# A vision tower on one core: the expert stage begun inside the last steps of the attention stage

### Which function is being tuned?

```python
h = _L0_tok_ref(x, ...)                                  # patches -> (64, 196, 192)
h = h + _L0_attn_ref(_layernorm(h), ...)                 # 12 heads, q and k normed, softmax, projection
h = h + _L0_ffn_ref(_layernorm(h), ...)

def _L0_ffn_ref(x, Wg, W1, b1, W2, b2):
    scores = softmax(mean(x, axis=1) @ Wg.T)             # one gate for each image, E = 3
    sel = argmax(scores)                                 # one expert for each image
    y = gelu(x @ W1[sel] + b1[sel]) @ W2[sel] + b2[sel]  # 192 -> 768 -> 192
    return y * scores[sel]
```

### What does the change do?

- The gate is computed twice: in the drain for the images 0 to 60 (`EARLY = B - 3`), and once more, for all 64, in steps 2 to 5 of the second stage, of which the last three entries are kept.
- The second stage's buffers start behind the first stage's weights, over the memory of the pixels and patches, which the first stage leaves first, and end within it (`after_pixels`).
- The output of even images goes to bank 3 and X (bank 5), of odd images to Y (bank 6) and W (bank 4); before, to banks 3 and 4, and 5 and 6.
- The loads of the first normed images and of the first h1 are issued within the drain (`load_first`), experts 1 and 2 are loaded and split at other places of the drain, and the first image's expert is copied and its first product, gelu and halves come before the last image's y2 is transposed.
- All engines have a new order for the last six steps; of the reordering the diff below shows only the end.
- Six steps of the second stage are written out ahead of its loop, before two.

```diff
+        after_weights = used[0]
         own_x = [take(128, CB * G) for _ in range(2)]
         opp_x = [take(128, CB, OPP, OPP) for _ in range(2)]
         row_sum = take(128, CB, SIDE, OPP)
         xcat = [take(128, CB, G) for _ in range(4)]
         xsq = take(128, CB, G)
+        after_pixels = used[0]
...
-        used[0] = after_shared
+        used[0] = after_weights
...
+        y_bank = ((bank[3], X), (Y, W))
+        EARLY = B - 3
+        GATE_STEPS = 10
...
-            step(Image(engine, 0, 0), True)
-            step(Image(engine, 1, 1), True)
-            with engine.Fori(0, TURNS_2) as turn:
-                for n in range(2, 6):
+            for n in range(6):
+                step(Image(engine, n, n % 4), True)
+            with engine.Fori(0, TURNS_2 - 1) as turn:
+                for n in range(6, 10):
                     step(Image(engine, engine.snap(turn * 4 + n), n % 4), True)
...
+            def load_first():
+
+                for s in range(2):
+                    sp.wait_ge(h1_saved[s], 16 * (B // 2 - 6))
+                    sp.wait_ge(y2_saved[s], 48 * (B // 2 - 6))
+                sp.wait_ge(patch_ready[1], B)
+                sp.wait_ge(square_sums_ready, B)
+                zero = Image(sp, 0, 0)
+                for d in range(2):
+                    load_normed(zero, d)
+                    load_h1(zero, d)
+                load_normed(zero, 2)
+
             last = Image(sp, B - 1, (B - 1) % 4)
             save_y2(last, -7)
             save_h1(last, -7)
             save_y2(last, -6)
             save_h1(last, -6)
             save_h1(last, -5)
+            load_first()
+            save_y2(last, -5)
+            load_expert(1)
             save_h1(last, -4)
-            save_y2(last, -5)
             save_y2(last, -4)
             save_h1(last, -3)
-            load_expert(1)
+            save_y2(last, -3)
+            load_expert(2)
             save_h1(last, -2)
-            save_y2(last, -3)
+            save_h1(last, -1)
             save_y2(last, -2)
-            load_expert(2)
-            save_h1(last, -1)
             save_y2(last, -1)
             save_h1(last, 0)
             save_y2(last, 0)
@@ -462,35 +503,6 @@
             for s in range(2):
                 sp.wait_ge(h1_saved[s], 16 * (B // 2))
                 sp.wait_ge(y2_saved[s], 48 * (B // 2))
-
-            sp.wait_ge(y2T_high, B)
-            sp.wait_ge(o_ready[2], B)
...
+            def gate_exps(turn):
+
+                act.wait_ge(gate_step, GATE_STEPS * turn + 3)
+                n = (EARLY, B)[turn]
+                act.activation(g_exp[0:n], g_sub[0:n], ACT.Exp).then_inc(gate_exp, 1)
...
             exps(last, 0, 10)
+            gate_exps(0)
             exps(last, 0, 11)
+            expert_high(2)
+            high_a(last, 0)
             norm_h1(last, -1)
-            high_a(last, 0)
             high_y2(last, -1)
-            expert_high(2)
             norm_h1(last, 0)
+            hidden_part(zero, 0, 0)
+            hidden_part(zero, 0, 1)
+            hidden_part(zero, 0, 2)
             high_y2(last, 0)
-
-
-            act.wait_ge(gate_step, 3)
-            act.activation(g_exp, g_sub, ACT.Exp).then_inc(gate_exp, 1)
...
+            def gate_shift(turn):
+
+                n = (EARLY, B)[turn]
+                dve.wait_ge(logits_ready, turn + 1)
+                gate_do(dve.tensor_scalar(g_logit[0:n], Z[0:n, 0:E], 1.0 / (G * S_ACT), None, ALU.mult))
+                gate_do(dve.tensor_reduce(g_max[0:n], g_logit[0:n], AX_X, ALU.max))
+                gate_do(dve.tensor_scalar(g_sub[0:n], g_logit[0:n], g_max[0:n, 0:1], None, ALU.subtract))
+
+            def gate_choice(turn):
+
+                n = (EARLY, B)[turn]
+                gate_do(dve.tensor_scalar(g_is[0:n], g_sub[0:n], 0.0, None, ALU.is_ge))
+                for k in range(2):
+                    gate_do(dve.tensor_scalar(g_not[0:n, k:k + 1], g_is[0:n, k:k + 1], -1.0, float(k + 1), ALU.mult, ALU.add))
+                gate_do(dve.tensor_tensor(g_pair[0:n, 1:2], g_not[0:n, 0:1], g_not[0:n, 1:2], ALU.mult))
+
+            def gate_weight(turn):
+
+                n = (EARLY, B)[turn]
+                dve.wait_ge(gate_exp, turn + 1)
+                gate_do(dve.tensor_reduce(g_sum[0:n], g_exp[0:n], AX_X, ALU.add))
+                gate_do(dve.reciprocal(g_pair[0:n, 0:1], g_sum[0:n]))
+                dve.tensor_copy(g_wide[0:n], g_pair[0:n].unsqueeze(2).to_broadcast([n, 2, T])).then_inc(gate_wide, 1)
+
+            def gate_known(turn):
+
+                a, n = ((0, EARLY), (EARLY, B))[turn]
+                dve.wait_ge(gate_ready, turn + 1)
+                gate_do(dve.tensor_copy(gate[:, a:n], Z[0:T, B + a:B + n]))
+                dve.tensor_copy(expert[:, a:n], Z[0:1, 2 * B + a:2 * B + n]).then_inc(expert_known, 1)
+                dve.wait_ge(expert_known, turn + 1)
...
             turn_a(last, -1)
-            low_y2(last, -2)
-            expert_low(1, 0)
+            gate_shift(0)
             residual(last, -1)
+            gate_choice(0)
+            turn_o(last, 0, 0)
             stats_h1(last, -1)
-            turn_o(last, 0, 0)
-            expert_low(1, 1)
             turn_o(last, 0, 1)
+            gate_weight(0)
             turn_o(last, 0, 2)
             norm_attn(last, 0)
+            gate_known(0)
             low_a(last, 0)
+            expert_low(2, 0)
             turn_a(last, 0)
             low_y2(last, -1)
+            expert_low(2, 1)
             residual(last, 0)
             stats_h1(last, 0)
-            expert_low(2, 0)
-            expert_low(2, 1)
+            experts_done()
+            choose(zero, 0)
+            choose(zero, 1)
+            low_hidden_part(zero, 0, 0)
+            low_hidden_part(zero, 0, 1)
+            low_hidden_part(zero, 0, 2)
             low_y2(last, 0)
...
+                if im.stands_at(2):
+                    gate_shift(1)
+                    gate_choice(1)
+                if im.stands_at(3):
+                    gate_weight(1)
+                if im.stands_at(5):
+                    gate_known(1)
...
+            def gate_logits(turn):
+
+                pe.wait_ge(later_weights_in, LATER_WEIGHTS * 16)
+                pe.wait_ge(y2T_high, (EARLY, B)[turn])
+                wait(pe, expert_known, turn)
+                pe.wait_ge(q_ready[1], B)
+                n = (EARLY, B)[turn]
+                for k in range(NKC):
+                    last = pe.matmul(Z[0:n, 0:E], gate_sum[k * TAIL:128, k, 0:n], gate_w[k * TAIL:128, k],
+                                     start=(k == 0), stop=(k == NKC - 1))
+                last.then_inc(logits_ready, 1)
+
+            def gate_spread(turn):
+
+                pe.wait_ge(gate_wide, turn + 1)
+                n = (EARLY, B)[turn]
+                for k in range(2):
+                    last = pe.matmul(Z[0:T, (k + 1) * B:(k + 1) * B + n], g_wide[0:n, k], ident[0:n, 0:n], start=True, stop=True)
+                last.then_inc(gate_ready, 1)
+
+            def first_product(im, d, m):
+                s, s_x = im.slot(d), im.slot(d, 4)
+                n = im.index + d
+                if m == 0:
+                    wait(pe, w1_chosen, im.upto(d))
+                    if isinstance(n, int):
+                        wait(pe, x2_in[s_x], 32 * (n // 4 + 1))
+                    else:
+                        pe.wait_ge(x2_in[s_x], pe.snap((n - s_x) * 8 + 32))
+
+                wait(pe, hid_act[m], im.upto(d - 1))
+                if im.stands_at(-d):
+                    for pair in (4, 5):
+                        pe.wait_ge(prob_ready[pair], B)
+                    for g in range(3):
+                        pe.wait_ge(o_out[g], B)
+                for c in range(2):
+                    f = (2 * m + c) * 128
+                    last = model_product(bank[m][:, c * G:(c + 1) * G],
+                                         lambda a, b, k, rows: w1_sel[s][rows, b, k, f:f + 128],
+                                         lambda a, b, k, rows: x2[s_x][rows, k, a], 0, B1_LOW + 1)
+                last.then_inc(hid_ready[m], 1)
...
+                    wait(pe, y_read, im.upto(-2))
+                    if im.stands_at(0):
+                        pe.wait_ge(v_ready, B)
+                    if im.stands_at(1):
+                        pe.wait_ge(y2T_split, B)
+                for c in range(2):
+                    for j in range(2):
+                        for n, (a, b) in enumerate(((0, 0), (0, 1), (1, 0))):
+                            last = pe.matmul(y_bank[s][j][0:T, 0:D],
...
-            turn_y2(last, -2)
+            scores(last, 0, 1)
+            gate_logits(0)
             project_mm(last, -1)
-            scores(last, 0, 1)
+            scores(last, 0, 2)
             weigh(last, 0, 0)
-            scores(last, 0, 2)
             weigh(last, 0, 1)
             weigh(last, 0, 2)
+            gate_spread(0)
             turn_y2(last, -1)
             project_mm(last, 0)
+            first_product(zero, 0, 0)
```

(211 more changed lines are left out.)

525 lines of the change are left out of this document (160 added, 365 removed).

### What did one profiled run look like?

How to read it: one execution, slowest core, us unless ns; L and a number is a source line. 1 busy time by engine, 2 the same in 40 slices (tenths; PEclk the granted TensorE clock), 3 DMA queues, 4 the chain that set the end, 5 groups by cost and what they waited for, 6 DMA issues and landing times.

```text
span 1404.6 us, 44796 instructions
## 1 busy us (share of the span) xinstructions
PE 1311.6 (93%) x14888; PEld 1109.6 (79%) x14888; DVE 1149.2 (82%) x3391; ACT 1032.0 (73%) x2383; POOL 853.8 (61%) x914
## 2 busy tenths in 40 slices
PE   4878999999999999999999999998749999999998
PEld 3666777777777777877777777777549999999998
DVE  3677888888888888888888888889757777777776
ACT  1557888888888888888888888897735555555554
POOL 5979989889889888899898898974110000000000
PEclk9889999999999999999999999999759999999999
DMA  4344433423333333233333333310232333233232
GB/s 155 112 141 131 129 102 99 135 95 106 127 99 116 113 99 132 97 101 133 97 111 121 99 127 101 101 59 26 66 89 81 84 85 91 81 88 89 82 89 74
DMA packets 76575, 142.66 MB, mean 102 GB/s; under 512 B 10887, under 2 KB 59241, under 8 KB 76491
## 3 DMA queue, kind: packets, MB, share of 16 engines
q1 hardware_dynamic: 76524, 142.02, 32.4%
HBM read 109.86 MB, written 32.11 MB: 101 GB/s over the span
## 4 chain that ended last, share of the span: by engine, by line
PE 78%; DVE 8%; issue 3%; ACT 2%; POOL 2%; DMA 0%; DVEq 0%; SPq 0%; POOLq 0%; ACTq 0%
PE bank L1901 22%; PE bank L1931 14%; PE bank L2301 14%; PE bank L2031 10%; PE bank L1993 5%; PE bank L2045 5%; PE bank L2011 4%; PE bank L1954 3%; ACT arena L783 1%; PE bank L2058 1%; DVE bank L1330 1%; PE bank L1942 1%; DVE arena L1407 1%; DVE bank L1298 1%; DVE arena L1414 1%
## 5 line engine op out<-in xcount | busy, mean ns | idle before, releaser
L1901 PE MATMUL bank<-arena 128*128 128x196 f16 (+3 forms) x3200 | 384.7, 268 | 7.0 <-DMA arena<-y_scratch 3.4
L802 ACT ACTIVATE arena<-bank 98x392 f32<-98x392 f32 x768 | 339.2, 499 | 57.7 <-PE bank L2011 57.7
L1901 PEld LDWEIGHTS bank<-arena 128*128 128x128 f16 (+2 forms) x3200 | 298.1, 110 | 67.2 <-issue 42.3
L1931 PE MATMUL bank<-arena 128*98 128x193 f32 x1536 | 281.4, 332 | 28.1 <-ACT arena L783 21.6
L1931 PEld LDWEIGHTS bank<-arena 128*98 128x98 f32 x1536 | 244.0, 166 | 40.6 <-issue 39.7
L2301 PE MATMUL bank<-arena 128*98 128x192 f16 x2304 | 221.0, 246 | 0.0
L2301 PEld LDWEIGHTS bank<-arena 128*98 128x98 f16 x2304 | 198.8, 124 | 0.0
L546 POOL TENSOR_TENSOR arena<-arena 128x1260 f32<-128x1260 f32 x64 | 184.4, 2881 | 14.2 <-DMA arena<-in_own 14.2
L2031 PE MATMUL bank<-arena 98*32 98x196 f32 x3072 | 171.9, 342 | 7.0 <-DVE arena L1382 4.7
L1135 ACT ACTIVATE arena<-arena 128x392 f16<-128x392 f32 x192 | 101.8, 530 | 103.9 <-PE bank L2301 103.8
L565 POOL TENSOR_TENSOR arena<-arena 128x1176 f32<-128x1176 f32 x64 | 173.4, 2709 | 0.1
(11 more groups left out here) (119 smaller groups left out, 2193.1 us busy)
## 6 DMA issues: line engine op xcount, KB each, us to landing
arena<-in_opposite SPq DMA_DIRECT2D x64, 675.0 KB, 4.1
arena<-in_own SPq DMA_DIRECT2D x64, 588.0 KB, 5.2
h_scratch<-arena SPq DMA_DIRECT2D x64, 147.0 KB
arena<-h_scratch SPq DMA_DIRECT2D x64, 147.0 KB
out<-arena SPq DMA_DIRECT2D x64, 147.0 KB
y_scratch<-arena SPq DMA_DIRECT2D x128, 49.0 KB, 1.9
y_scratch<-arena SPq DMA_DIRECT2D x64, 98.0 KB, 2.1
arena<-y_scratch SPq DMA_DIRECT2D x64, 98.0 KB, 2.4
```

What stands on the lines that cost most here:

```text
L802: last = act.activation(prob[h], S[h % 4][0:T, 0:2 * G], ACT.Exp, scale=HD ** 0.5 / (S_QK * S_QK))
L1901: last = pe.matmul(dst, left(x_half, w_half, chunk, slice(0, rows)), right(x_half, w_half, chunk, slice(0, rows)), start=(n == 0), stop=(n ...
L1931: last = pe.matmul(X[0:T, j * (D + 1):(j + 1) * (D + 1)], xcat[s][:, c, j * T:(j + 1) * T], tok_full[:, c], start=(c == 0), stop=(c == CB ...
```

### How long did it take before?

| | before |
|---|---|
| time, median of 3 runs (lowest to highest), us | 1404.12 (1402.84 to 1406.41) |
| time of the profiled execution, us | 1406.41 |
| its span, us | 1404.6 |
| mean granted TensorE clock | 0.972 |
| PE busy, share of the span | 1311.6 us, 93% |
| DVE, ACT, POOL busy, share of the span | 82%, 73%, 61% |
| stretch 1140 to 1300 us (160 us): PE, DVE, ACT busy | 160.00, 125.16, 88.99 us |

### What was expected?

The prediction took TensorE, busy without a gap, to bound the second stage, and a chain of short waits the drain before it. Sum: 1404.1 - 10.3 (earlier start) + 1.5 (second gate) = 1395.3, so about 1395.5 us, range 1389.5 to 1401.

### Faster or slower?

Change in run time: -0.28%.

| | before | after |
|---|---|---|
| time, median of 14 runs (lowest to highest), us | 1404.34 (1402.56 to 1406.41) | 1401.28 (1396.75 to 1404.97) |
| ratio of after to before, with its 95% interval | | 0.9972 (0.9963 to 0.998) |
| profiled execution, us (span) | 1406.41 (1404.6) | 1400.37 (1398.6) |

The change makes the kernel 0.28% faster, 3 to 4 us; forecast were 8.8 us. The page of the kernel after: its busy times, and busy tenths in 40 slices, are nearly those of before.

The account below looks back on a forecast made before the run.

Parts of the forecast that it names:

- The second stage begins some 10 us earlier relative to the drain: Start of the second stage: first product near 1032 us, first second product near 1039.5 instead of 1049.76, 10 us earlier.
- The drain up to the last statistics keeps its length within 2 us: Drain before the second stage: length kept, give or take 2 us; VectorE gains small gate steps, expert splits move forward.
- The second gate costs 1.5 us: Second stage: two 1.28 us table loads, ScalarE waiting for VectorE and late hidden halves put 1.5 us on TensorE's path.
- The base of the sum: Whole kernel: the 1404.1 us from which the forecast took 10.3 us and to which it added 1.5 us.
- The second stage otherwise keeps its length: Second stage: TensorE is busy without a gap and other engines have slack, so its length should stay.

### Why the gain was 3 to 4 us where 8.8 were forecast

The forecast was 1395.5 us (1389.5 to 1401.0): a second stage begun 10.3 us earlier behind a drain as long as before, less 1.5 us for the second gate. Measured were 1401.28 us, a ratio of 0.9972 (0.9963 to 0.998). The direction was right, the size was not.

The main cause: the drain did not keep its length. The last six images' steps, put in a new order to make room for the early start, take longer by themselves: with this order alone, one gate and the second stage begun behind the last y2 as before, the kernel took 1.0026 of before (1.0017 to 1.0036), some 3.7 us by the ratio (2.5 by the medians), where the forecast had put nothing. The early start took 10.3 us off that (1408.20 to 1397.91 us), as forecast, and the second gate gave 2.5 us back instead of 1.5. In ratios, 0.26% less 0.72% and plus 0.18% are the measured 0.28%.

Two executions of the kernels before and after with the same mean clock of 0.975 split the time as follows. The last residual is VectorE's addition behind the last image's projection, the first second product the point at which the second stage runs without a gap:

| | before | after | difference, us |
|---|---|---|---|
| start to last residual | 1026.74 | 1030.18 | +3.4 |
| last residual to first second product | 20.5 | 9.7 | -10.8 |
| first second product to the end | 354.8 | 358.4 | +3.6 |
| span | 1402.1 | 1398.3 | -3.8 |

Step by step:

- **The second stage begins some 10 us earlier relative to the drain: right.** The stretch from the last residual to the first second product fell by 10.8 us. With the new order of the drain in both kernels and one gate in both, the early start took the time from 1408.20 to 1397.91 us, 10.3 us.
- **The drain up to the last statistics keeps its length within 2 us: wrong, and the largest miss.** By the times it is the 0.26% above. In the traces the last statistics came 1.8 us later than in the execution that the forecast was read from (1031.90 against 1030.06 us), which is still within the 2 us, and the last residual 3.4 us later than in an execution at the same mean clock. The forecast argued that the low halves of the expert weights (VectorE's step that splits them in two f16 parts) only move forward. With the early start and its extra steps put into the old order of the drain they did cost: TensorE waited 3.98 us ahead of the last-but-one projection instead of 1.52, the last residual came at 1034.92 us, and the kernel was no faster than before at all (1.0001, 0.9991 to 1.0011). The new order on the four compute engines brought it back to 1030.18 us and 0.9972.
- **What in the new order costs the 0.26% is not settled.** In the changed kernel 2.9 us of low halves (1.35, 0.56 and 0.95 us) stand in VectorE's queue directly ahead of the transposition that the last-but-one projection waits for. But TensorE waited only 0.23 us for it, since its own queue was busy until then, mostly at the low clock. All of the 3.4 us has come about by the last-but-one residual. With the low halves back in their old places and the late start the kernel measured 1.0009 (0.9996 to 1.0023), and with TensorE's projection back as well 1.0020 (1.0006 to 1.0035).
- **The second gate costs 1.5 us: too small, and TensorE waited for something else.** Without it the kernel took 0.9954 of before (0.9941 to 0.9967), 0.18% or 2.5 us less than with it, though the intervals overlap; the second stage was 2.9 us shorter in the trace. The forecast had the cost come from ScalarE: table changed, a wait for VectorE (2.08 us), table changed back, hidden halves late. All of that happened, but in this stretch TensorE waited only for copies of w1, three times, 0.47, 0.86 and 0.51 us. Each of these copies has a part of the gate directly ahead of it in VectorE's queue. From the start of the copy of w2 to that of w1 it took 2.77, 1.97 and 2.10 us there (1058.76 to 1061.53, 1066.61 to 1068.58, 1078.04 to 1080.14), and 0.67 us in a step without gate work (1072.18 to 1072.85). The middle wait also has the late gelu behind it, which put VectorE's low halves of the hidden values late. The run without the second gate kept two small copies at the third of these places, and kept one wait there, 0.5 us. The two small gate products on TensorE, 0.48 and 0.56 us, are the rest.
- **The base of the sum was one execution.** The profile of before that the sum was read from ended at 1406.41 us, where the median of 14 runs is 1404.34. A second execution, at 0.975 instead of 0.972 mean clock, began its second stage at 1047.26 and not at 1049.76 us. Some 2 us of the 9.64 that the first pair of traces shows belong to that. The second stage's length, 354.84 us from the first second product to the end, was the same in both; the drain's was not (last residual at 1028.68 and 1026.74 us).
- **The second stage otherwise keeps its length: right.** Without the second gate it is 355.56 us from the first second product to the end, against 354.84.

The low granted clock in the drain is the strongest rival for the missing gain, and it is not ruled out. From 1000 to 1010 us the granted clock is 0.50 (1.2 GHz) in the kernel after, and 0.50 or 0.66 in the kernel before, after 10 us in which TensorE was busy 5.7 to 6.3 us. But in the next 10 us the kernel before came back to 0.95 in one execution and 0.67 in another, and the kernel after to 0.58. In the kernel before the last-but-one projection took 1.16 us in the first of these executions and 2.13 in the second, and the last residual came at 1026.74 and 1028.68 us; in the kernel after it took 2.16 us. So the same mean clock over a whole execution does not mean the same clock in the drain, and of the 3.4 us some 1.9 can be clock, an estimate from the distance of these two executions of one kernel. The new order without the early start also ran at a lower mean clock than the kernel before beside it (medians 0.969 and 0.973). 48 more matmuls in the drain's gaps, whose results nobody reads, raised the mean clock to 0.977 from 0.974 and left the ratio where it was (0.9967, 0.9956 to 0.9979), but they take time of their own. So the clock goes with the spread of runs, and its part in the missing gain stays open.

On the table changes, the Trainium skill, "ScalarE: Activation LUTs", section "What ACT_TABLE_LOAD costs", gives about 1283 ns for the load and about as much again for a drain with it. The trace agrees with the load, 1.28 us at each of the three, and not with the rest: from the end of the exp (1060.04 + 0.21) to the start of the gelu at 1061.56 it is 1.31 us in all, and the measured figure is the one to use here.

### What carries over to other kernels?

Work that is pulled forward into a drain is not free because the engines look idle there: look for whether it stands in an in-order queue ahead of what the chain waits for, and price it as if it were on the chain. The low halves in the old order and the gate's parts ahead of the copies of w1 were both of this kind. An overlap and the order that makes room for it are worth measuring apart and together; here the overlap in the old order gave nothing, the new order without the overlap lost 0.26%, and only both together gained 0.28%. And read a gain from distances within one trace, or from executions with the same granted clock in the stretch that changed, since one execution lay 2 us beside its kernel's median, and two with different clocks in the drain had its last residual 1.9 us apart.

### What did the runs show of the hardware?

- The time of unchanged code goes with the mean granted clock from run to run: 1403.2 us at 0.977, 1406.9 at 0.969 in the kernel before, and 1396.75 at 0.979 to 1404.97 at 0.969 in the kernel after. In two executions of the kernel before the stretch from 1000 to 1010 us had a clock of 0.50 and of 0.66. The Trainium skill, "TensorE: Matmul & The Clock Gate", section "What's actually happening", says that how many matmuls run cold varies between runs of one kernel; the traces agree.
- GpSimd's two-column step of the norm took 0.69 us with VectorE idle beside it, and 1.23 to 1.73 us while VectorE did a low half or copied w1 beside it. That is how the low halves moved behind the last statistics still held up the norm: the four GpSimd steps took 3.20 us with them (1031.87 to 1035.07) and 1.45 us without (1033.63 to 1035.08). The first line is from the timeline of the kernel with the new order and the late start, the next two from the kernel after, GpSimd's step and the copy of w1 beside it:

```profile
1034.11 0.70 POOL L613 TENSOR_TENSOR arena<-arena 98x2 f32<-98x2 f32 x1
```

```profile
1032.71 1.37 POOL L612 TENSOR_TENSOR arena<-arena 98x2 f32<-98x2 f32 x1
1033.09 0.96 DVE L1692 COPY arena<-arena 128x3072 f16 x1 [0.94 <-issue]
```
